# The first norm of an attention and expert layer, taken batch by batch instead of in two halves

## The chip, the cores and the metric

The kernel runs on one core of a Trainium2 chip. The core has TensorE (matrix products, PE in the profile), VectorE (DVE), ScalarE (ACT), GpSimd (POOL) and SyncE (SP, which here only issues transfers); 16 DMA engines move data between HBM and the on-chip memory. The engines run their own instruction lists side by side and meet at semaphores. The metric is the device time of one execution in microseconds; less is better.

## The reference

Input x has 8 batches of 256 rows of 256 features, in f32. All of it is normed first, and both parts of the layer work on that normed x:

```python
xn = _layernorm(x, axis=-1)
s = _L0_attn_ref(xn, g_norm, Wq, Wkv, Wout, g_out)
g = _silu(_L0_ffn_ref(xn, Wr, router_bias, affinity, te_W1, te_b1, te_W2, te_b2, Wg, Wu, Wd, Sg, Su, Sd))
x = x + s * g

def _layernorm(x, axis=-1, eps=1e-05):
    m = jnp.mean(x, axis=axis, keepdims=True)
    v = jnp.var(x, axis=axis, keepdims=True)
    return (x - m) / jnp.sqrt(v + eps)
```

The attention part norms again, projects to 16 heads of 128 with one shared key and value head, l2-norms queries and keys, takes a softmax and projects back. The expert part takes a mean per batch through a small network to a task distribution, adds it to router logits (64 experts), sends each row to its top 4 experts (hidden size 64, SiLU gate), adds two shared experts with hidden size 256 each, and its SiLU multiplies the attention part.

## The kernel before, in words

All 2048 rows lie in `x_sb` as 16 tiles of 128 rows (128 partitions, one row of 256 features each); a batch is two tiles (TT = 2, B = 8). The program is in blocks; within a block each engine has its list, written by hand, and the order in it is the order in which the engine works. The change touches the start of the first block, which prepares everything: the first norm, the transposes of the normed rows, the router logits, the task, the top 4, the ranks and slots of the tokens, and, spread between these, the shared experts. Blocks for the routed experts and for the attention follow.

The start goes as follows.

- SyncE issues eight loads of x, one per batch (L296). The first four count up the semaphore `x_loaded0`, the last four `x_loaded1`. Then it issues the shared weights `sh_raw` (L297), later two stores of the normed rows to HBM (`xn_rows`, L302), one for each half, each issued after the norms of that half and followed by a wait until it has landed, and then the attention weights `wa_raw` (L305).
- ScalarE issues 13 loads of small constants, among them `ident` and the router weights `wr_sb`, which TensorE needs first.
- VectorE (L505 to L539) waits for the first four loads and takes the moments of tiles 0 to 7: `bn_stats` for each tile (L512), `bn_aggr` for each (L515), one add of epsilon for all eight variances (L518, `var_eps`). Then the same for tiles 8 to 15 with the second semaphore. Then it norms the 16 tiles in place (L522), the first eight after the first root, the others after the second, and counts `xn_ready` at the end of each batch.
- GpSimd takes the root: `pow(var_eps, -0.5)` for the eight columns of a half (L371), and later a third one, `again` (L373), for the variance that the attention's own norm needs.
- TensorE transposes each batch when it is normed (L389, into `ps_xn`), and one step behind multiplies the previous batch with the router weights (L397, into `ps_sg`). ScalarE copies the transposed batch to `xn_t` (L332) and the logits (L336). After the eighth batch TensorE goes on with the product for the task (L405), the shared experts' gate and up products (L418, L428) and the rest.
- ScalarE waits for both stores of the normed rows before its first SiLU (L357). GpSimd gathers rows for the experts from `xn_rows` (L289) when the tokens of the slots are known.

Of the kernel before, what the change touches and what calls it, by code (L numbers as in the profile page):

```python
# [16 lines left out]
ALU = mybir.AluOpType  # L17
# [4 lines left out]
EPS = 1e-5  # L22
# [5 lines left out]
def build(nc, x, w_attn, g_norm, g_out, wr_t, r_bias, aff_rows, w1_t, b1, w2_t, b2, w_expert, w_shared, ident_in, tri_in, iota_in, out):  # L28
    B, N, D = x.shape
# [10 lines left out]
    TT = N // P  # L40
    KC = D // P
    TILES = TOK // P
# [8 lines left out]
    x_rows = x.rearrange("b (t p) d -> p (b t) d", p=P)  # L51
# [5 lines left out]
    with ExitStack() as whole:  # L57
        def sem(name):
            return whole.enter_context(nc.semaphore(name))

        def sbuf(ctx, name, shape, dt=F32):
            return ctx.enter_context(nc.sbuf_tensor(name, shape, dt))
# [4 lines left out]
        def bcast(a, shape):  # L67
            return a.to_broadcast(shape)


        x_sb = sbuf(whole, "x_sb", [P, TILES, D])
# [87 lines left out]
        meanvar = sbuf(prep, "meanvar", [P, TILES, 2])  # L159
        var_eps = sbuf(prep, "var_eps", [P, TILES])  # L160
        rstd = sbuf(prep, "rstd", [P, TILES])
# [52 lines left out]
        SH = SHC // P  # L214
        STEPS = B * SH // 2

        x_loaded = [sem(f"x_loaded{k}") for k in range(2)]
        const_loaded = sem("const_loaded")
        turn_loaded = sem("turn_loaded")
        half_set = sem("half_set")  # L220
# [1 line left out]
        var_ready = sem("var_ready")  # L222
        rstd_ready = sem("rstd_ready")
        xn_ready = sem("xn_ready")
# [53 lines left out]
        def of_batch(b, n):  # L278

            return slice(b * n, (b + 1) * n)  # L280

        def load_experts(sp, d):
            _, experts_of = nc.values_load_multi_w_load_instructions(owners[0:1, 2 * d:2 * d + 2], engines=(mybir.EngineType.SP,), min_val=0, max_val=E - 1)
            for k, e in enumerate(experts_of):
                sp.dma_start(we[:, d % RING, k, :], w_expert[bass.ds(e, 1)].rearrange("e p n -> p (e n)")).then_inc(we_loaded[d % RING], 16)

        def load_rows(d):
            for k in range(2):
                nc.gpsimd.indirect_dma_start(x_in[:, d % WBUF, k, :], None, xn_rows,  # L289
                                             bass.IndirectOffsetOnAxis(token_of[:, 2 * d + k:2 * d + k + 1], 0)).then_inc(xe_loaded[d % WBUF], 16)  # L290

        with nc.Block() as block:
            @block.sync
            def _(sp):
                for b in range(B):
                    sp.dma_start(x_sb[:, b * TT:(b + 1) * TT, :], x_rows[:, b * TT:(b + 1) * TT, :]).then_inc(x_loaded[2 * b // B], 16)  # L296
                sp.dma_start(sh_raw[:, :], w_shared).then_inc(sh_loaded, 16)  # L297
                tiled = xn_rows.rearrange("(t p) d -> p t d", p=P)
                for k in range(2):
                    of = slice(k * TILES // 2, (k + 1) * TILES // 2)  # L300
                    sp.wait_ge(xn_ready, (k + 1) * B // 2)
                    sp.dma_start(tiled[:, of, :], x_sb[:, of, :]).then_inc(xn_stored, 16)  # L302
                    sp.wait_ge(xn_stored, 16 * (k + 1))
                sp.wait_ge(sh_loaded, 16)
                sp.dma_start(wa_raw[:, :], w_attn).then_inc(wa_loaded, 16)  # L305
                sp.wait_ge(owners_kept, 1)
                for d in range(RING):
                    load_experts(sp, d)
# [54 lines left out]
            @block.gpsimd  # L363
            def _(pool):
                nc.gpsimd.memset(half_row[:, :], -0.5).then_inc(half_set, 1)
                nc.gpsimd.memset(minus_half[:, :], -0.5).then_inc(half_set, 1)
                pool.wait_ge(half_set, 2)
                for k in range(2):
                    of = slice(k * TILES // 2, (k + 1) * TILES // 2)
                    pool.wait_ge(var_ready, k + 1)  # L370
                    nc.gpsimd.tensor_tensor(rstd[:, of], var_eps[:, of], half_row[:, of], ALU.pow).then_inc(rstd_ready, 1)  # L371
                pool.wait_ge(var_ready, 3)
                nc.gpsimd.tensor_tensor(again[:, :], var_again[:, :], half_row[:, :], ALU.pow)  # L373
                pool.wait_ge(tokens_kept, 1)
                for d in range(WBUF):
                    load_rows(d)
# [121 lines left out]
            def _(dve):  # L498
                chain = [0]

                def then(ins):
                    chain[0] += 1
                    ins.then_inc(ln_step, 1)
                    dve.wait_ge(ln_step, chain[0])

                nc.vector.memset(ones_b[:, :], 1.0).then_inc(tri_ready, 1)
                nc.vector.memset(before_b[:, 0, :], 0.0)
                HALF = TILES // 2

                def moments(tiles):  # L510
                    for t in tiles:
                        last = nc.vector.bn_stats(stats[:, t, :], x_sb[:, t, :])  # L512
                    then(last)
                    for t in tiles:
                        last = nc.vector.bn_aggr(meanvar[:, t, :], stats[:, t, :])  # L515
                    then(last)
                    of = slice(tiles[0], tiles[-1] + 1)
                    nc.vector.tensor_scalar(var_eps[:, of], meanvar[:, of, 1], EPS, None, ALU.add).then_inc(var_ready, 1)  # L518

                def normed(dst, tiles, ready):  # L520
                    for t in tiles:
                        last = nc.vector.tensor_scalar(dst[:, t, :], x_sb[:, t, :], meanvar[:, t, 0:1], rstd[:, t:t + 1], ALU.subtract, ALU.mult)  # L522
                        if t % TT == TT - 1:
                            last.then_inc(ready, 1)


                halves = [range(0, HALF), range(HALF, TILES)]
                for k in range(2):
                    dve.wait_ge(x_loaded[k], 16 * B // 2)
                    moments(halves[k])  # L530
                for k in range(2):
                    dve.wait_ge(rstd_ready, k + 1)
                    normed(x_sb, halves[k], xn_ready)
                then(nc.vector.reciprocal(var_back[:, :], var_eps[:, :]))
                then(nc.vector.tensor_tensor(var_norm[:, :], meanvar[:, :, 1], var_back[:, :], ALU.mult))
                nc.vector.tensor_scalar(var_again[:, :], var_norm[:, :], EPS, None, ALU.add).then_inc(var_ready, 1)
                dve.wait_ge(var_ready, 3)
                nc.vector.tensor_scalar(eps_q[:, :], var_again[:, :], L2_EPS / (SCALE * SCALE * SCALE), None, ALU.mult)
                nc.vector.tensor_scalar(eps_k[:, :], var_again[:, :], L2_EPS / SCALE, None, ALU.mult)  # L539

# [17 lines left out]
                for t in range(TT):  # L558
                    last = nc.vector.tensor_tensor(logits4[:, :, t, :], logits4[:, :, t, :], ps_dom, ALU.add)
# [14 lines left out]
                for t in range(TILES):  # L574
                    last = nc.vector.max(top[:, t, :], choice[:, t, :])
                then(last)
                shared_hid(1)
                for t in range(TILES):
                    last = nc.vector.max_index(top_at[:, t, :], top[:, t, :], choice[:, t, :])
# [4 lines left out]
                for k in range(TOPK):  # L584
                    last = nc.vector.tensor_tensor(hit[k], bcast(iota_bf[:, :].unsqueeze(1), [P, TILES, E]),
                                                   bcast(top_b[:, :, k].unsqueeze(2), [P, TILES, E]), ALU.is_equal)
# [4 lines left out]
                for k in range(2):  # L591
                    last = nc.vector.tensor_tensor(mask_part[k], hit[2 * k], hit[2 * k + 1], ALU.add)
# [11 lines left out]
                for g in range(1, TILES // RUN):  # L604
                    last = nc.vector.tensor_tensor(inner[:, g, :, :], inner[:, g, :, :],
                                                   bcast(inner[:, g - 1, RUN - 1, :].unsqueeze(1), [P, RUN, E]), ALU.add)
# [18 lines left out]
                for k in range(0, TOPK, 2):  # L625
                    for i in range(2):
                        last = nc.vector.tensor_tensor(part[i], hit[k + i], choice[:, :, :], ALU.mult)
                    then(last)
                    shared_hid(5 + k // 2)
                    for i in range(2):  # L630
                        last = nc.vector.tensor_reduce(slot_f[:, :, k + i], part[i], AX_X, ALU.add)
# [10 lines left out]
                for t in range(TILES):  # L642
                    if t >= HOTS:
                        dve.wait_ge(hots_used, t - HOTS + 1)
                    for k in range(TOPK):
                        nc.vector.tensor_scalar(at_place[:, t % HOTS, k, :], iota_h[:, :], place_f[:, t, k:k + 1], None, ALU.is_equal)
                        last = nc.vector.tensor_scalar(in_block[:, t % HOTS, k, :], iota_h[:, :], block_f[:, t, k:k + 1], token_id[:, t:t + 1], ALU.is_equal, ALU.mult)
# [839 lines left out]
```

## Time and profile before

| | us |
|---|---|
| median of 3 runs | 799.59 |
| lowest and highest run | 796.78, 805.3 |
| the profiled execution's own time | 797.65 |
| its span in the trace | 795.9 |
| TensorE busy | 719.0 (90%) |
| VectorE busy | 626.7 (79%) |
| GpSimd busy | 474.1 (60%) |
| ScalarE busy | 438.5 (55%) |

The span is from the first to the last instruction of the profiled execution; the execution's own time lies 1.75 us above it. Busy time is the time in which at least one instruction of an engine runs. In the timeline an instruction's idle time before it and what ended that stands in brackets; merged rows give the time from the first start to the last end. A matmul of f32 stands as several instructions.

### The profile page before, as it was taken

To read this page: it belongs to the slowest core of one execution; us is meant where nothing else is said; L and a number is where in the kernel's file an instruction comes from. 1 tells how busy PE (TensorE), PEld (TensorE's weight loads), DVE (VectorE), ACT (ScalarE), POOL (GpSimd) and SP (SyncE) were. 2 spreads that over 40 slices of the span, in tenths; PEclk is the share of its full clock that TensorE was granted. 3 is DMA by queue.
4 is the path that set the end of the run, shared out by engine and by line. 5 is a ranking of instruction groups with operands and counts; after the bars stand their busy time and mean duration, and the time that the engine had idled before them with its cause. 6 is when DMAs were issued, how large, how long until landed. Compare 5 with 4: busy or idle time off the path is not lost. (4 is left out here: it accounts for less than half of the span.)

```text
span 795.9 us, 17101 instructions
## 1 busy us (share of the span) xinstructions
PE 719.0 (90%) x5543; PEld 634.4 (80%) x5543; DVE 626.7 (79%) x1249; ACT 438.5 (55%) x1127; POOL 474.1 (60%) x418
## 2 busy tenths in 40 slices
PE   1999799889999995799999999999999999999993
PEld 1877687878888894688888888888888888888873
DVE  5178781698666674589898998998998998898895
ACT  1620111634444452677776776777776776777761
POOL 1100003777777761676776777776786786777771
PEclk9999899999999997899999999999999999999998
DMA  6800611699999971121122222222222222221211
GB/s 217 327 4 21 181 58 53 220 323 319 380 374 355 358 259 67 34 60 60 50 74 61 67 71 56 60 73 57 63 71 61 64 65 56 79 60 53 79 54 66
DMA packets 58213, 99.74 MB, mean 125 GB/s; under 512 B 10000, under 2 KB 35344, under 8 KB 57904
## 3 DMA queue, kind: packets, MB, share of 16 engines
q1 hardware_dynamic: 37696, 56.51, 22.3%
q0 software_dynamic: 9216, 25.18, 10.3%
q10 hardware_dynamic: 11248, 17.41, 5.9%
q8 instruction: 26, 0.43, 0.2%
q14 instruction: 27, 0.22, 0.1%
HBM read 77.96 MB, written 21.10 MB: 124 GB/s over the span
## 5 line engine op out<-in xcount | busy, mean ns | idle before, releaser
L289 POOL DMA_INDIRECT x_in<-xn_rows,token_of x128 | 126.4, 988 | 132.5 <-DVE token_of L659 93.9
L1388 POOL TENSOR_TENSOR pair_lo<-pair_f,pair_hi 128x512 fp32r<-128x512 f32 x64 | 89.6, 1400 | 68.7 <-ACT pair_hi L1240 68.7
L1331 DVE TENSOR_TENSOR w_lo<-w_f,w_hi 128x1024 fp32r<-128x1024 f32 x64 | 114.1, 1783 | 3.9 <-ACT w_hi L1218 3.9
L1210 ACT ACTIVATE w_f<-ps_s 128x1024 f32<-128x1024 f32 x64 | 65.7, 1027 | 88.8 <-PE ps_s L1070 88.8
L1400 POOL TENSOR_TENSOR q_scale<-q_var,minus_half 128x4 f32<-128x4 f32 x64 | 75.3, 1176 | 29.9 <-DVE q_var L1350 28.4
L1385 POOL TENSOR_TENSOR pair_f<-w_f 128x512 f32<-128x512 f32 x64 | 83.3, 1301 | 4.1 <-ACT w_f L1210 2.3
L826 DVE TENSOR_TENSOR he<-ps_gu,gate_e 64x256 f32<-64x256 f32 x128 | 54.6, 427 | 36.8 <-ACT gate_e L762 35.1
L1068 PE MATMUL ps_q<-wa_hi,xs_hi 128*128 128x256 f32 x256 | 77.6, 303 | 0.0
L1374 POOL DMA_INDIRECT sh_raw<-slot_y,slots x64 | 68.7, 1074 | 12.5 <-issue 12.5
L1338 DVE TENSOR_TENSOR ot_lo<-ot_f,ot_hi 128x512 fp32r<-128x512 f32 x64 | 74.7, 1167 | 1.4 <-ACT ot_hi L1234 1.4
L746 PE MATMUL ps_y<-we,he 128*128 128x128 f32 x512 | 68.9, 278 | 6.7 <-DVE he L826 6.6
L757 ACT ACTIVATE xe<-ps_x 128x512 f32<-128x512 f32 x64 | 38.1, 597 | 66.4 <-PE ps_x L723 66.3
L1173 PE MATMUL ps_acc<-wa_hi,ot_hi 128*128 128x256 f32 x256 | 70.9, 277 | 2.8 <-DVE ot_lo L1338 2.8
L1070 PE MATMUL ps_q<-wa_hi,xs_lo 128*128 128x256 f32 x256 | 72.9, 285 | 0.0
L1069 PE MATMUL ps_q<-wa_lo,xs_hi 128*128 128x256 f32 x256 | 72.9, 285 | 0.0
L1175 PE MATMUL ps_acc<-wa_hi,ot_lo 128*128 128x256 f32 x256 | 70.8, 276 | 0.0
L1174 PE MATMUL ps_acc<-wa_lo,ot_hi 128*128 128x256 f32 x256 | 70.7, 276 | 0.0
L1253 ACT ACTIVATE q_sq<-ps_q 128x128 f32<-128x128 f32 x256 | 66.7, 279 | 7.0 <-PE ps_q L1070 7.0
L746 PEld LDWEIGHTS ps_y<-we,he 128*128 128x128 f32 x512 | 62.2, 192 | 9.0 <-DVE he L826 9.0
L1218 ACT ACTIVATE w_hi<-w_f 128x1024 fp32r<-128x1024 f32 x64 | 67.9, 1061 | 2.3
L735 PE MATMUL ps_gu<-xe,we 128*128 128x128 f32 x512 | 67.7, 275 | 0.2 <-ACT xe L757 0.2
L1311 DVE TENSOR_TENSOR q_norm<-ps_q,q_scale 128x512 f32<-128x512 f32 x64 | 43.9, 687 | 26.7 <-POOL q_scale L1400 26.6
(203 smaller groups left out, 2076.4 us busy)
## 6 DMA issues: line engine op xcount, KB each, us to landing
we<-w_expert SPq DMA_DIRECT2D x128, 192.0 KB, 4.3
slot_y<-y_out ACTq DMA_DIRECT2D x64, 256.0 KB, 4.8
rec_b<-rec_line SPq DMA_DIRECT2D x64, 256.0 KB, 3.2
wa_raw<-w_attn SPq DMA_DIRECT2D x1, 4352.0 KB, 13.8
x_sb<-x SPq DMA_DIRECT2D x8, 256.0 KB, 5.7
xn_rows<-x_sb SPq DMA_DIRECT2D x2, 1024.0 KB, 4.6
x_in<-xn_rows,token_of POOLq DMA_INDIRECT x128
x_back<-x SPq DMA_DIRECT2D x8, 256.0 KB, 3.6
```

The lines of the kernel that those rows point to most:

```text
L289: nc.gpsimd.indirect_dma_start(x_in[:, d % WBUF, k, :], None, xn_rows, bass.IndirectOffsetOnAxis(token_of[:, 2 * d + k:2 * d + k + 1], 0)) ...
L746: last = nc.tensor.matmul(ps_y[n][:, k, h * DW:(h + 1) * DW], he[:, n, h, cols], we[:, w, k, DOWN:WE], start=True, stop=True)
L1068: nc.tensor.matmul(dst, l_hi, r_hi, start=start, stop=False)
L1069: nc.tensor.matmul(dst, l_hi, r_lo, start=False, stop=False)
L1070: return nc.tensor.matmul(dst, l_lo, r_hi, start=False, stop=stop)
L1173: nc.tensor.matmul(ps_acc[:, t, :], ot_hi[:, i, cols], wo_hi[:, head, :], start=begin, stop=False, skip_group_check=True)
L1175: last = nc.tensor.matmul(ps_acc[:, t, :], ot_lo[:, i, cols], wo_hi[:, head, :], start=False, stop=end, skip_group_check=True)
L1331: nc.vector.tensor_tensor(w_lo[:, i, :, :], w_f[:, :, :], w_hi[:, i, :, :].bitcast(F32), ALU.subtract).then_inc(w_lo_ready, 1)
L1338: nc.vector.tensor_tensor(ot_lo[:, hp % 2, :], ot_f[:, :], ot_hi[:, hp % 2, :].bitcast(F32), ALU.subtract).then_inc(ot_lo_ready, 1)
L1385: nc.gpsimd.tensor_tensor(pair_f[:, :], w_f[:, 0, :], w_f[:, 1, :], ALU.add).then_inc(pair_ready, 1)
L1388: nc.gpsimd.tensor_tensor(pair_lo[:, :], pair_f[:, :], pair_hi[:, :].bitcast(F32), ALU.subtract).then_inc(pair_lo_ready, 1)
L1400: nc.gpsimd.tensor_tensor(q_scale[:, :], q_var[:, :], minus_half[:, 0:4], ALU.pow).then_inc(qscale_ready, 1)
```

## The change

The loads of x get a semaphore each. VectorE takes the moments of batch 0, and then for each batch the moments of the next one followed by the norm of this one. GpSimd takes a root of two columns per batch instead of two of eight. The code of the other engines is the same; numbers on the semaphores `var_ready` follow the new count.

```diff
-        x_loaded = [sem(f"x_loaded{k}") for k in range(2)]
+        x_loaded = [sem(f"x_loaded{b}") for b in range(B)]
...
                 for b in range(B):
-                    sp.dma_start(x_sb[:, b * TT:(b + 1) * TT, :], x_rows[:, b * TT:(b + 1) * TT, :]).then_inc(x_loaded[2 * b // B], 16)
+                    sp.dma_start(x_sb[:, b * TT:(b + 1) * TT, :], x_rows[:, b * TT:(b + 1) * TT, :]).then_inc(x_loaded[b], 16)
...
-                for k in range(2):
-                    of = slice(k * TILES // 2, (k + 1) * TILES // 2)
-                    pool.wait_ge(var_ready, k + 1)
+                for b in range(B):
+                    of = of_batch(b, TT)
+                    pool.wait_ge(var_ready, b + 1)
                     nc.gpsimd.tensor_tensor(rstd[:, of], var_eps[:, of], half_row[:, of], ALU.pow).then_inc(rstd_ready, 1)
-                pool.wait_ge(var_ready, 3)
+                pool.wait_ge(var_ready, B + 1)
...
-                HALF = TILES // 2
-
-                def moments(tiles):
+
+                def moments(b):
+                    tiles = range(b * TT, (b + 1) * TT)
+                    dve.wait_ge(x_loaded[b], 16)
                     for t in tiles:
                         last = nc.vector.bn_stats(stats[:, t, :], x_sb[:, t, :])
                     then(last)
                     for t in tiles:
                         last = nc.vector.bn_aggr(meanvar[:, t, :], stats[:, t, :])
                     then(last)
-                    of = slice(tiles[0], tiles[-1] + 1)
-                    nc.vector.tensor_scalar(var_eps[:, of], meanvar[:, of, 1], EPS, None, ALU.add).then_inc(var_ready, 1)
-
-                def normed(dst, tiles, ready):
-                    for t in tiles:
-                        last = nc.vector.tensor_scalar(dst[:, t, :], x_sb[:, t, :], meanvar[:, t, 0:1], rstd[:, t:t + 1], ALU.subtract, ALU.mult)
-                        if t % TT == TT - 1:
-                            last.then_inc(ready, 1)
-
-
-                halves = [range(0, HALF), range(HALF, TILES)]
-                for k in range(2):
-                    dve.wait_ge(x_loaded[k], 16 * B // 2)
-                    moments(halves[k])
-                for k in range(2):
-                    dve.wait_ge(rstd_ready, k + 1)
-                    normed(x_sb, halves[k], xn_ready)
+                    nc.vector.tensor_scalar(var_eps[:, of_batch(b, TT)], meanvar[:, of_batch(b, TT), 1], EPS, None, ALU.add).then_inc(var_ready, 1)
+
+                def normed(b):
+                    dve.wait_ge(rstd_ready, b + 1)
+                    for t in range(b * TT, (b + 1) * TT):
+                        last = nc.vector.tensor_scalar(x_sb[:, t, :], x_sb[:, t, :], meanvar[:, t, 0:1], rstd[:, t:t + 1], ALU.subtract, ALU.mult)
+                    last.then_inc(xn_ready, 1)
+
+
+                moments(0)
+                for b in range(B):
+                    if b + 1 < B:
+                        moments(b + 1)
+                    normed(b)
                 then(nc.vector.reciprocal(var_back[:, :], var_eps[:, :]))
```

VectorE at its start, as the kernel before has it, from the first statistics to the last norm (`stats`, `meanvar`, `var_eps` and `rstd` are the steps of the norm of `x_sb`; what an instruction waits for stands in brackets):

```order
L512 BN_STATS stats<-x_sb 128x6 [waits x_loaded0]
L512 BN_STATS stats<-x_sb 128x6 x7
L515 BN_AGGR meanvar<-stats 128x2 [waits ln_step]
L515 BN_AGGR meanvar<-stats 128x2 x7
L518 TENSOR_SCALAR var_eps<-meanvar 128x8 [waits ln_step]
L512 BN_STATS stats<-x_sb 128x6 [waits x_loaded1]
L522 TENSOR_SCALAR x_sb<-x_sb,meanvar,rstd 128x256 [waits rstd_ready]
L522 TENSOR_SCALAR x_sb<-x_sb,meanvar,rstd 128x256 x7
```

And VectorE at the same place in the changed kernel, from the first statistics to the norm of batch 0 and the first statistics of batch 2:

```order
L513 BN_STATS stats<-x_sb 128x6 [waits x_loaded0]
L513 BN_STATS stats<-x_sb 128x6
L516 BN_AGGR meanvar<-stats 128x2 [waits ln_step]
L516 BN_AGGR meanvar<-stats 128x2
L518 TENSOR_SCALAR var_eps<-meanvar 128x2 [waits ln_step]
L513 BN_STATS stats<-x_sb 128x6 [waits x_loaded1]
L513 BN_STATS stats<-x_sb 128x6
L516 BN_AGGR meanvar<-stats 128x2 [waits ln_step]
L518 TENSOR_SCALAR var_eps<-meanvar 128x2 [waits ln_step]
L523 TENSOR_SCALAR x_sb<-x_sb,meanvar,rstd 128x256 [waits rstd_ready]
L523 TENSOR_SCALAR x_sb<-x_sb,meanvar,rstd 128x256
L513 BN_STATS stats<-x_sb 128x6 [waits x_loaded2]
```

The norm of two tiles moved ahead of the statistics of all later batches but one; before, all 16 statistics stood ahead of the first norm.

GpSimd's first computing instructions, one piece of the difference (- before, + changed):

```order
 L365 MEMSET half_row 128x16
 L366 MEMSET minus_half 128x8
 L371 ISA
-L371 TENSOR_TENSOR rstd<-var_eps,half_row 128x8 x2
+L371 TENSOR_TENSOR rstd<-var_eps,half_row 128x2 x8
 L373 TENSOR_TENSOR again<-var_again,half_row 128x16
```

Nothing moved past the roots; they became eight smaller ones, each with its own wait for `var_ready`.

## Rows read from the trace of the kernel before

**Rows 1.** The page's slices: TensorE busy, its granted clock, DMA, in tenths

```profile
PE   1999799889999995799999999999999999999993
...
PEclk9999899999999997899999999999999999999998
DMA  6800611699999971121122222222222222221211
```

**Rows 2.** Timeline, start of VectorE, ScalarE, GpSimd: start us, us, engine, line, operation

```profile
8.17 2.71 DVE L512 BATCH_NORM_STATS2 stats<-x_sb 128x6 f32<-128x256 f32 x8 [7.13 <-DMA x_sb<-x]
8.33 1.28 ACT L332 ACT_TABLE_LOAD   x1 [8.33 <-issue]
10.91 0.64 DVE L515 BATCH_NORM_AGGREGATE meanvar<-stats 128x2 f32<-128x6 f32 x8
11.59 0.17 DVE L518 TENSOR_SCALAR var_eps<-meanvar 128x8 f32<-128x8 f32 x1
11.91 1.65 POOL L371 TENSOR_TENSOR rstd<-var_eps,half_row 128x8 f32<-128x8 f32 x1 [11.03 <-DVE var_eps L518]
12.84 2.71 DVE L512 BATCH_NORM_STATS2 stats<-x_sb 128x6 f32<-128x256 f32 x8 [1.08 <-DMA x_sb<-x]
...
16.34 5.25 DVE L522 TENSOR_SCALAR x_sb<-x_sb,meanvar,rstd 128x256 f32<-128x256 f32 x16
...
18.35 0.38 ACT L332 ACTIVATE xn_t<-ps_xn 128x256 f32<-128x256 f32 x1 [8.74 <-PE ps_xn L389]
```

**Rows 3.** Timeline of TensorE alone, 17 to 33 us

```profile
17.22 1.94 PE L389 MATMUL ps_xn<-ident,x_sb 128*128 128x128 f32 x8 [17.22 <-DVE x_sb L522]
19.24 1.97 PE L397 MATMUL ps_sg<-wr_sb,xn_t 128*128 128x64 f32 x8
21.00 1.06 PE L389 MATMUL ps_xn<-ident,x_sb 128*128 128x128 f32 x4
...
25.91 1.06 PE L389 MATMUL ps_xn<-ident,x_sb 128*128 128x128 f32 x4
...
27.72 0.61 PE L389 MATMUL ps_xn<-ident,x_sb 128*128 128x128 f32 x4
...
30.29 0.61 PE L389 MATMUL ps_xn<-ident,x_sb 128*128 128x128 f32 x4
...
32.77 0.45 PE L405 MATMUL ps_small<-x_sum,w_sb 128*128 128x8 f32 x3
```

**Rows 4.** Busy us by engine (x instructions), granted clock, DMA share, GB/s

```profile
14.00:16.00 2.00, 0.00 (x0) 0.00 (x0) 1.97 (x11) 0.00 (x0) 0.00 (x0) 1.00 0.52 174
...
19.00:27.00 8.00, 7.92 (x39) 7.76 (x39) 3.69 (x16) 3.53 (x17) 2.90 (x1) 1.00 0.69 232
```

**Rows 5.** Issues of transfers: count, KB, us to landing (issued 0.73, 4.30, 1.67)

```profile
x_sb<-x SPq DMA_DIRECT2D x1, 256.0 KB, 3.4
...
x_sb<-x SPq DMA_DIRECT2D x1, 256.0 KB, 8.5
...
wr_sb<-wr_t ACTq DMA_DIRECT2D x1, 64.0 KB, 4.1
```

**Rows 6.** By line: durations in ns, min/median/max, first and last start

```profile
L1393 POOL TENSOR_TENSOR k_scale<-k_var,minus_half x8: 725/726/728, 314.8 to 715.7; 128x2 f32<-128x2 f32 x8
...
L1018 POOL TENSOR_TENSOR o_rstd<-o_var,minus_half x8: 726/1176/1181, 412.4 to 789.7; 128x2 f32<-128x2 f32 x8
...
L522 DVE TENSOR_SCALAR x_sb<-x_sb,meanvar,rstd x16: 401/404/407, 16.3 to 21.2; 128x256 f32<-128x256 f32 x16
```

**Rows 7.** The stores' time to landing, the first SiLU, the first gather

```profile
xn_rows<-x_sb SPq DMA_DIRECT2D x2, 1024.0 KB, 4.6
...
40.57 0.60 ACT L357 ACTIVATE gate_s<-ps_sg 128x512 f32<-128x512 f32 x1
...
119.05 1.16 POOL L289 DMA_INDIRECT x_in<-xn_rows,token_of  x1 [93.90 <-DVE token_of L659]
```

**Rows 8.** Timeline of TensorE, one group of the shared experts

```profile
86.56 3.73 PE L418 MATMUL ps_sg<-xn_t,sh_raw 128*128 128x256 f32 x8
```

More of the change, by code:

```diff
@@ L536, in _ @@
                 nc.vector.tensor_scalar(var_again[:, :], var_norm[:, :], EPS, None, ALU.add).then_inc(var_ready, 1)
-                dve.wait_ge(var_ready, 3)
+                dve.wait_ge(var_ready, B + 1)
                 nc.vector.tensor_scalar(eps_q[:, :], var_again[:, :], L2_EPS / (SCALE * SCALE * SCALE), None, ALU.mult)
```

## The prediction

> **What bounds the kernel now.** I read the page's slices first, 19.9 us each [rows 1]: TensorE stands at 9 tenths or more in nearly all, and at 1 in the first. Then the start in order of time [rows 2]. VectorE waits until 8.17 us for four of the eight loads of x, takes the moments of half the tiles (until 11.76), waits again for the other four (12.84), takes their moments, and only at 16.34 begins to norm. The root of the first half, which GpSimd had at 13.56 (11.91 plus 1.65), lies unused for 2.8 us. TensorE's own rows until 33 us come next [rows 3]: the first transpose is at 17.22, and once it runs, the 16 norms (5.25 us, so 0.66 us per batch, [rows 2]) come faster than TensorE takes a batch, 2.45 us (21.00 to 25.91 for two). So up to 17.2 us everything waits for the first norm, and after it TensorE paces the loop. Between the transposes at 25.91 and those at 27.72 the same four go from 1.06 to 0.61 us, and a batch from 2.45 to 1.28 (27.72 to 30.29 for two). I read this as the step from 1.2 to 2.4 GHz, at about 27.2 us, although the granted clock already reads 1.00 in the slow stretch [rows 4]. The loop's end is the start of the next product, 32.77.
>
> **The loads.** Each load of x has its own row with its time to landing; the first and the last of the eight are shown [rows 5]: 0.73 + 3.4 = 4.1 us and 4.30 + 8.5 = 12.8 us. The six between land at 5.0, 6.1, 8.2, 8.3, 9.9 and 10.8. With a semaphore per load VectorE starts at about 4.3 (4.1 and a small lag), not at 8.17. The loads are issued as before, at no cost.
>
> **VectorE's work per batch.** Eight statistics take 2.71 us, so two take 0.75 (spacing 0.33 to 0.34, and a tail); eight aggregates take 0.64, so two take 0.23; the epsilon add takes 0.17 [rows 2]. With the two gaps between them that is 1.2 us less 0.05, so 1.15 per batch; two norms take 0.66. Before, the eight batches cost 3.6 + 3.6 + 5.25 = 12.4 us; now 8 x 1.81 = 14.5. The smaller groups cost about 2 us more, on an engine that starts 3.9 us earlier. In front of norm b now stands the wait for load b+1, with norm b, all later moments and, through them, TensorE queued behind it. It costs nothing where the load is down: moments of batch 3 come at about 9 us and its load at 8.2, those of batch 7 at about 16.3 and its load at 12.8; the others have more room, batch 1 included (5.0 against 5.45).
>
> **The roots.** Two roots of 8 columns become eight of 2. Two rows have that very form: `k_scale` 726 ns and `o_rstd` 1176 ns (median) [rows 6]. From the epsilon add to GpSimd's start are 0.15 us [rows 2]; I allow as much back. A root is thus 1.0 to 1.5 us away; I take 1.2, nearer the first, since both are followed by a VectorE wait but the start has less other work. The next batch's moments and the norm before cover 1.81 us of it: no cost in batches 1 to 6, and up to 1.5 us per batch if that cover were gone. Root 0 has only moments above it (1.15: stall 0 to 0.35), root 7 only a norm (0.66: stall 0.4 to 0.8).
>
> So the batches are normed at 4.3 + 1.15 + 1.81 = 7.3 us, then 9.1, 10.9, 12.7, 14.5, 16.3, 18.1, and the last, with its stall, at 19.3. Before, they were from 17.2 to 21.6.
>
> **TensorE and ScalarE.** The router weights are down by 1.67 + 4.1 = 5.8 us [rows 5], so the transposes of batch 0 run at 7.4. Their copies can't: ScalarE issues constant loads until 8.3 and then loads its table until 9.61 [rows 2]. That lay under the wait for the norm; now it is what is late next. Copies at 9.61, and the first logits 0.89 us later (18.35 to 19.24 before, [rows 2, 3]): 10.5. The transposes of batch 1 stand ahead of them and are done at about 10.2, so 10.5 holds. From the first logits to the loop's end took 32.77 - 19.24 = 13.53 us [rows 3]; with the same slow stretch, 10.5 + 13.5 = 24.0. Batches arrive every 1.81 us, faster than 2.45, and the last transposes come at 21.5, after 19.3: no stall of VectorE's reaches TensorE. **The loop ends 8.7 us earlier.** If the slow stretch counts from the very first transposes (10 us, not 8 from the first logits), one batch more is fast and the saving is 9.2; I take 8.7, since TensorE now has two holes of 0.3 to 0.8 us near its start.
>
> **What is behind.** The chain of task, logits, top-k, ranks and tokens runs on TensorE, VectorE and ScalarE in turns until the first gather at 119.05 [rows 7]; nothing in it is due at a fixed time. Transfers: the first store of normed rows, behind the fourth norm, is issued at 12.8; the engines are busy with the shared weights until about 15.6 (52% of 14 to 16 us, [rows 4]), so it lands by 12.8 + 4.6 + 2.8 = 20.2; the second by 24.8 [rows 7]. SyncE's load of `wa_raw` is queued behind both, so it moves 3.4 us less than the rest (before, 19.04 + 4.6 + 4.6 = 28.2 against 24.8), but its first reader stands in the expert part, after the gather: nothing. ScalarE waits for both stores ahead of the first SiLU, due at 40.57 - 8.7 = 31.9 [rows 7]: 7 us of room. In the expert part DMA is at 9 tenths for six slices [rows 1], but it is fed by the gathers, so it moves as a whole.
>
> **Sum.** 797.65 us (the profiled execution, its span 795.9 with 1.75 around it) - 8.7 = 789.0 us. The median of the runs shown is 1.9 us higher, so against it 799.6 - 8.7 = 790.9 us.
>
> **The clock and the skill.** The rows show the slow stretch from TensorE's first work on. The Trainium skill (TensorE: Matmul & The Clock Gate, Part 1) says that the throttled state is the default and activity releases it. By that the stretch moves with the work, and the sum is 789.0; with a rise at a fixed moment it would be rival 2's, 793.2. No row here shows which.
>
> **Rivals.**
> 1. *Clock early.* If the clock rises as soon as TensorE's work is steady, VectorE paces the loop: last transposes at 19.4, plus 32.77 - 30.29 = 2.48 [rows 3], end 21.9, a saving of 10.9: 788.7. Against it: before, the rows stay slow from the first logits at 19.24 to 27.2.
> 2. *Clock late.* If it rises at 27.2 us whatever runs before, the last transposes are at 12.3 + 5 x 2.45 = 24.5, the end at 28.3, a saving of 4.5: 795.1.
> 3. *The engines block each other.* Root b now runs beside norm b-1. If a norm waits out a whole root (0.73 to 1.18, [rows 6]), a batch takes 2.76, the last is ready at 26.6, the end is 29.2, a saving of 3.6: 796.0. Against it: VectorE's 16 norms took 401 to 407 ns [rows 6], and the second root began beside the first of them. The Trainium skill (Advanced Engine Details and Errata, VectorE Performance Modes) says that GpSimd and VectorE's two-port instructions block each other; where it held for these norms, this rival would be the forecast, and the row disagrees.
> 4. *Given back behind.* The loop saves, but later pauses fall otherwise and the clock with them. A group of eight matmuls of 256 columns took 3.73 us at 86.56 against 1.9 elsewhere [rows 8], and the clock's line is below 9 in slices 5, 16 and 17 [rows 1]; a slow stretch of 5 to 8 us more costs half of it, 2.5 to 4: 793.5 to 795. One less: 787 to 788.5.
> 5. *Slower.* The sparse early feed keeps TensorE at 1.2 GHz past the loop, and each group of eight costs 1.8 us more: five groups eat the 8.7, more than nine make the kernel 1% slower (807). It decides only if the clock is still low some 20 us after the loop. Against it: no hole of over 0.8 us in TensorE's work is forecast.
>
> **How the numbers follow.** Forecast (saving 8 to 9.5) 0.56; early 0.10; late 0.09; blocking 0.05; given back 0.15; slower 0.05. The runs shown spread over 8.5 us, so a median carries 1 to 2 us of its own. The low end is the early clock, 788.7, less that and one slow stretch: 785.5. The high end is the blocking, 796.0, plus 1: 797. A measurement can tell about 1% from no change, here 791.6 us. The forecast sits 0.7 us under it, so 0.6 of its chance falls there, with the early clock and a third of the fourth case: faster 0.50. Slower by over 1%, 0.04; same 0.46.
>
> **What would show it.** Statistics of batch 0 at 4.3 us, pairs of norms every 1.8, first transposes at 7.4, first copy at 9.6 right behind the table load, transposes 2 to 4 spaced 2.45, the product after the loop at 24, the first gather at 110.4, the rest alike. I am wrong if norms wait for roots in the middle batches (rival 3), if transposes are spaced 1.8 (rival 1), if matmuls stay slow until 27 us (rival 2), or if the gather is early but the end is not (rival 4).

## The result and the profile after

| | before | changed |
|---|---|---|
| median of 12 runs, us | 798.63 | 791.18 |
| lowest and highest | 795.87, 805.3 | 786.31, 799.4 |
| profiled execution | 797.65 | 790.55 |
| its span | 795.9 | 788.8 |

The ratio is 0.9878, 95% interval 0.9846 to 0.9909: 1.2% faster. The medians of all twelve runs differ by 7.5 us (0.9%); the forecast was 790.9 us, 8.7 us less than before. The ratios in this document leave out runs more than 1.5% above the fastest of the same kernel (here 799.4 and 798.58, below two of ten runs with the loads alone, four of twelve with 56 spare products in the kernel before, and one of the kernel before beside them), although nothing in the traces or runs shows that these were disturbed. Timed a second time, beside two of the experiments, the changed kernel had 788.76 us against 799.62, a ratio of 0.9859 (0.9805 to 0.9914).

The start in order of time, the changed kernel (start us, us, engine, line, operation); it answers to [rows 2]:

```profile
3.62 0.75 DVE L513 BATCH_NORM_STATS2 stats<-x_sb 128x6 f32<-128x256 f32 x2 [2.59 <-DMA x_sb<-x]
...
4.69 0.17 DVE L518 TENSOR_SCALAR var_eps<-meanvar 128x2 f32<-128x2 f32 x1
4.99 0.75 DVE L513 BATCH_NORM_STATS2 stats<-x_sb 128x6 f32<-128x256 f32 x2
5.01 0.71 POOL L371 TENSOR_TENSOR rstd<-var_eps,half_row 128x2 f32<-128x2 f32 x1 [4.12 <-DVE var_eps L518]
...
6.14 0.73 DVE L523 TENSOR_SCALAR x_sb<-x_sb,meanvar,rstd 128x256 f32<-128x256 f32 x2
...
7.37 0.75 DVE L513 BATCH_NORM_STATS2 stats<-x_sb 128x6 f32<-128x256 f32 x2 [0.51 <-DMA x_sb<-x]
...
8.52 0.73 DVE L523 TENSOR_SCALAR x_sb<-x_sb,meanvar,rstd 128x256 f32<-128x256 f32 x2
...
9.04 1.28 ACT L332 ACT_TABLE_LOAD   x1 [9.04 <-issue]
...
10.31 0.73 DVE L523 TENSOR_SCALAR x_sb<-x_sb,meanvar,rstd 128x256 f32<-128x256 f32 x2
10.33 0.38 ACT L332 ACTIVATE xn_t<-ps_xn 128x256 f32<-128x256 f32 x1
...
12.09 0.73 DVE L523 TENSOR_SCALAR x_sb<-x_sb,meanvar,rstd 128x256 f32<-128x256 f32 x2
...
18.44 0.73 DVE L523 TENSOR_SCALAR x_sb<-x_sb,meanvar,rstd 128x256 f32<-128x256 f32 x2 [0.27 <-POOL rstd L371]
```

VectorE starts 4.6 us earlier, when the first load is down, and norms a batch every 1.79 us (10.31 to 12.09). It waits once for a load (0.51 us, batch 2) and once for a root (0.27 us, the last batch). ScalarE's first copy stands right behind its table load, 2.2 us after the transposes of batch 0 end (8.09).

TensorE alone, the changed kernel; it answers to [rows 3]:

```profile
7.01 1.08 PE L389 MATMUL ps_xn<-ident,x_sb 128*128 128x128 f32 x4 [7.01 <-DVE x_sb L523]
...
9.31 1.12 PE L389 MATMUL ps_xn<-ident,x_sb 128*128 128x128 f32 x4 [1.21 <-DVE x_sb L523]
...
11.22 1.97 PE L397 MATMUL ps_sg<-wr_sb,xn_t 128*128 128x64 f32 x8 [0.80 <-ACT xn_t L332]
...
12.98 1.06 PE L389 MATMUL ps_xn<-ident,x_sb 128*128 128x128 f32 x4
...
15.44 1.06 PE L389 MATMUL ps_xn<-ident,x_sb 128*128 128x128 f32 x4
...
16.29 1.20 PE L397 MATMUL ps_sg<-wr_sb,xn_t 128*128 128x64 f32 x8
...
17.33 0.61 PE L389 MATMUL ps_xn<-ident,x_sb 128*128 128x128 f32 x4
...
23.66 0.56 PE L405 MATMUL ps_small<-x_sum,w_sb 128*128 128x8 f32 x4
```

TensorE has two holes near its start, 1.21 and 0.80 us. The pace is again 2.45 us per batch, then 1.28; the step to the fast rate is inside the eight matmuls at 16.29 (1.20 us, between 1.81 and 1.00). The loop ends at 23.66, 9.1 us earlier than the 32.77 of [rows 3].

The roots and norms of the changed kernel by line (ns, min/median/max), to [rows 6]; the load of x issued first, to [rows 5]; the first gather and the first SiLU, to [rows 7]:

```profile
L371 POOL TENSOR_TENSOR rstd<-var_eps,half_row x8: 708/789/794, 5.0 to 17.6; 128x2 f32<-128x2 f32 x8
```

```profile
L523 DVE TENSOR_SCALAR x_sb<-x_sb,meanvar,rstd x16: 405/408/414, 6.1 to 18.8; 128x256 f32<-128x256 f32 x16
```

```profile
x_sb<-x SPq DMA_DIRECT2D x1, 256.0 KB, 2.9
```

```profile
109.35 1.16 POOL L289 DMA_INDIRECT x_in<-xn_rows,token_of  x1 [86.61 <-DVE token_of L657]
```

```profile
31.46 0.60 ACT L357 ACTIVATE gate_s<-ps_sg 128x512 f32<-128x512 f32 x1
```

The gain can be followed down the program: 9.1 us at the loop's end, 9.7 at the first gather, 9.7 at the first transposes of the expert part (139.8, now 130.1), 8.1 at the first transposes of the attention part (318.7, now 310.6), 7.1 at the span's end. The later slow stretches are alike in the two: 11.09 and 10.74 us of TensorE work at a granted clock of 0.66 in the 20 us around the start of the attention part.

```profile
304.00:324.00 20.00, 11.09 (x54) 10.13 (x53) 5.72 (x27) 5.42 (x23) 3.07 (x4) 0.66 0.09 33
```

```profile
296.00:316.00 20.00, 10.74 (x48) 9.67 (x48) 5.67 (x27) 5.76 (x23) 3.40 (x4) 0.66 0.09 34
```

(Busy us of TensorE, its weight loads, VectorE, ScalarE, GpSimd with instructions, granted clock, DMA share, GB/s; first before, then changed.)

### The profile page after: what moved, and what is told of

Its sections match the earlier page's. It is cut to its first block and busy times, and to the rows that moved or that the text cites. A ratio compares the mean times of both kernels' runs of the same rounds, so it can differ in the third digit from the quotient of the medians.

```text
span 788.8 us, 17112 instructions
## 1 busy us (share of the span) xinstructions
PE 718.0 (91%) x5542; PEld 633.8 (80%) x5543; DVE 628.9 (80%) x1255; ACT 438.4 (56%) x1127; POOL 477.3 (61%) x424
## 3 DMA queue, kind: packets, MB, share of 16 engines
q1 hardware_dynamic: 37696, 56.51, 21.6%
```

## The experiments

Below, "the loop's end" is the start of L405's product, as in the prediction. The ratios are to the kernel before, run on the same chip.

**Loads alone.** The kernel before with eight semaphores; VectorE's order is the old one.

```diff
-                    dve.wait_ge(x_loaded[k], 16 * B // 2)
...
                     for t in tiles:
+                        if t % TT == 0:
+                            dve.wait_ge(x_loaded[t // TT], 16)
```

> The kernel before with one semaphore for each load of x and nothing else: VectorE still takes the moments of eight tiles, then of the other eight, then norms, but its statistics wait load by load. If the gain of the change is that the first norm comes earlier (my theory), little is won here: the first statistics start at about 3.6 us instead of 8.2, the first epsilon add waits for load 4 (8.2) and ends near 9.9 instead of 11.76, the second waits for load 8 (12.8) and ends near 14.5 instead of 16.44, the first norm starts at 14.5, 1.8 us earlier, and the loop ends 1.8 us earlier, at 31.0. If the loads were the whole gain (rival), the loop would end near the 23.7 of the changed kernel.

Measured: ratio 0.9968 (0.9934 to 1.0002). The first norm starts at 13.43, 2.9 us earlier than in the kernel before:

```profile
13.35 0.17 DVE L520 TENSOR_SCALAR var_eps<-meanvar 128x8 f32<-128x8 f32 x1
13.43 5.25 DVE L524 TENSOR_SCALAR x_sb<-x_sb,meanvar,rstd 128x256 f32<-128x256 f32 x16
```

The loads came somewhat earlier here than I had them (13.43, not 14.5). The loop ended at 28.57, more than 2.9 us ahead of 32.77, since the matmuls were fast from 21.4 on, 7.1 us after the first transposes and not 10. By the ratio the loads are about a quarter of the gain (2.6 of 9.7 us, with an interval from 0 to 5.3; the medians of all runs, 797.88 and 799.96, differ by 2.1), not all of it.

**Order alone.** The changed kernel with the two old semaphores.

```diff
-                    dve.wait_ge(x_loaded[b], 16)
+                    dve.wait_ge(x_loaded[2 * b // B], 16 * B // 2)
```

> The changed kernel with the two semaphores of before for the loads, so batch by batch but starting at 8.2 us. My theory: statistics at 8.2, first norm at 10.6, first transposes at 11.4, TensorE paces from there as before (12.4 to 13.5 us from first logits, or 16.65 from the first transposes, as in the changed kernel's trace), wait for the second four loads hidden but for about 0 to 0.5 us: loop end at 27 to 28, so 5 to 6 us earlier than before and 3.5 to 4.5 later than the changed kernel. If the clock rose at a fixed moment (rival 2), the loop would end at 23.7 plus the full 4.4 us or less, with the step at 16.9 us as in the changed kernel.

Measured: ratio 0.9912 (0.9878 to 0.9947), so 7 us (4.2 to 9.8) or some three quarters of the gain, where 5 to 6 were expected. The first norm is at 9.72 and not at 10.6, since the first four loads were down at 7.43:

```profile
9.72 0.73 DVE L523 TENSOR_SCALAR x_sb<-x_sb,meanvar,rstd 128x256 f32<-128x256 f32 x2
```

The profiled execution disagrees with its own median: it took 799.81 us, with the loop's end at 31.22 and the matmuls slow throughout it, as the next product shows too (3.76 us, where the changed kernel's trace has 1.97). TensorE alone in that execution:

```profile
10.59 1.09 PE L389 MATMUL ps_xn<-ident,x_sb 128*128 128x128 f32 x4 [10.59 <-DVE x_sb L523]
...
31.22 0.97 PE L405 MATMUL ps_small<-x_sum,w_sb 128*128 128x8 f32 x4
32.04 3.76 PE L418 MATMUL ps_sg<-xn_t,sh_raw 128*128 128x256 f32 x8
```

So the step came neither at a fixed moment nor 8 or 10 us after TensorE's first work.

**The changed kernel again**, and **the kernel before again**, both unchanged.

> The changed kernel once more, unchanged, for the length of the slow stretch alone. In the traces so far it lasted from the first transposes 10.0 us (before), 9.9 (changed), 7.1 (loads only), over 24 (order only). If it is set by the program, it is 9.9 us again and the loop ends at 23.7; if it varies from execution to execution, as I now think, it ends anywhere between 7 and 24 us after the first transposes and the loop between 22 and 27.

> The kernel before once more, unchanged, for the length of its slow stretch. In the changed kernel it lasted 9.9 us after the first transposes in one execution and over 24 in another. Theory: it varies in the kernel before in the same way, so its loop ends anywhere between 30 and 39 us (32.8 in the first trace) while VectorE's and GpSimd's rows stay where they were within 0.5 us. Rival: the kernel before, which feeds TensorE without holes, always gets the clock up after 10 us and ends at 32.8; then part of the changed kernel's gain is lost to its holes.

Measured: 795.11 us with the loop's end at 29.23, and 806.44 us with the loop's end at 37.09. VectorE's rows stand within 0.7 us of where they were (the first norm of the kernel before at 16.01 and 16.34, the last norms of the changed kernel at 17.77 and 18.44); the matmuls are slow through the whole loop in both, and beyond it. The changed kernel's second execution, TensorE:

```profile
6.94 1.09 PE L389 MATMUL ps_xn<-ident,x_sb 128*128 128x128 f32 x4 [6.94 <-DVE x_sb L523]
...
29.23 0.97 PE L405 MATMUL ps_small<-x_sum,w_sb 128*128 128x8 f32 x4
30.05 3.76 PE L418 MATMUL ps_sg<-xn_t,sh_raw 128*128 128x256 f32 x8
```

And that of the kernel before:

```profile
16.89 1.94 PE L389 MATMUL ps_xn<-ident,x_sb 128*128 128x128 f32 x8 [16.89 <-DVE x_sb L522]
...
37.09 0.97 PE L405 MATMUL ps_small<-x_sum,w_sb 128*128 128x8 f32 x4
37.91 3.76 PE L418 MATMUL ps_sg<-xn_t,sh_raw 128*128 128x256 f32 x8
```

The rise can be dated closely. In every trace the first record of the granted clock begins where the matmuls' spacing halves (from 0.21 to 0.11 us in the loop): at 27.0 in the kernel before and 46.5 in its second execution, at 16.7 in the changed kernel, 34.3 in its second and 18.7 in its timed run below. Ahead of that record there is none, and the views print 1.00. Counted from the first transposes, the slow stretch is thus 9.8 and 29.6 us in the kernel before and 9.7, 27.3 and 11.8 in the changed one. It differs from execution to execution of the same program, and each kernel shows a short and a long one.

**Spare products in the changed kernel.** `warm` is a bf16 tile of ones that VectorE sets first; the result in `ps_small` is overwritten later.

```diff
+                pe.wait_ge(warm_set, 1)
+                for _ in range(20):
+                    nc.tensor.matmul(ps_small[:, :], warm[:, 0:P], warm[:, :], start=True, stop=True)
                 pe.wait_ge(turn_loaded, 32)
```

> The changed kernel with 20 spare bf16 products of 512 columns on TensorE from about 1.2 us on, into a bank that is overwritten later. Theory: the slow stretch begins with TensorE's first work, so it starts 5.8 us earlier and ends near 11 us instead of 16.9; then VectorE paces the loop (1.79 us per batch, last norm at 19.1) and the loop ends at about 21.7, 2 us earlier than in the changed kernel. The clock at a fixed moment (rival) leaves the step at 16.9 and the loop's end at 23.7. If only the transposes and logits themselves count, also 23.7.

Measured: ratio 0.9865 (0.9826 to 0.9904), which can't be told from the changed kernel's; loop's end at 26.79, not 21.7. The expectation failed, and the rows say how:

```profile
1.45 7.00 PE L404 MATMUL ps_small<-warm 128*128 128x512 bf16 x20 [1.45 <-DVE warm L511]
8.28 1.13 PE L391 MATMUL ps_xn<-ident,x_sb 128*128 128x128 f32 x8
12.06 1.10 PE L399 MATMUL ps_sg<-wr_sb,xn_t 128*128 128x64 f32 x8 [2.65 <-ACT xn_t L334]
13.01 0.70 PE L391 MATMUL ps_xn<-ident,x_sb 128*128 128x128 f32 x4
13.51 1.81 PE L399 MATMUL ps_sg<-wr_sb,xn_t 128*128 128x64 f32 x8
```

```profile
14.00:23.00 9.00, 9.00 (x46) 9.00 (x46) 5.31 (x24) 4.22 (x20) 4.77 (x4) 0.50 0.68 233
```

The spare products did bring the fast rate (eight transposes in 1.13 us at 8.28), then TensorE stood idle 2.65 us for ScalarE's copies, and at about 13.4 it fell: 1.06 and 1.81 us again, now with a granted clock of 0.50, which is 1.2 GHz. It rose at 23.6. This row also shows how the start is to be read: the same 1.81 us stand there with 1.00, where the trace has no record of the clock yet.

**Spare products in the kernel before**, 56 of them.

> The kernel before with 56 spare bf16 products of 512 columns on TensorE from about 1.2 us until 15 to 17.5. Theory: the clock is high when the first norm comes, the loop runs at 1.28 us per batch from the start and ends at 17.2 + 8 x 1.28 + 1 = 28.5 us instead of 32.8; the kernel is 4 us faster than before (0.5%). If the clock rises at a fixed moment near 27 us, nothing changes (32.8). Together with the warmed changed kernel it says how much of the 9.1 us is the earlier norm and how much the hidden slow stretch: 28.5 - 21.7 = 6.8 us would be left.

Measured: ratio 0.9953 (0.9914 to 0.9993), but the median of all twelve runs, 800.59 us, is that of the kernel before (799.96): no gain is shown, and the expectation of 4 us failed. In the profiled execution TensorE was idle 2.40 us before the first transposes, fast for the first of them only, at 0.50 from 18.1 to 31.7, and the loop ended at 34.97, not 28.5. An idle time stood between the spare products and the loop, as above.

```profile
17.57 1.67 PE L391 MATMUL ps_xn<-ident,x_sb 128*128 128x128 f32 x8 [2.40 <-DVE x_sb L528]
...
34.97 0.56 PE L410 MATMUL ps_small<-x_sum,w_sb 128*128 128x8 f32 x4
```

**Constants moved.** Eleven of ScalarE's thirteen loads go to SyncE, behind the shared weights.

```diff
                 sp.dma_start(sh_raw[:, :], w_shared).then_inc(sh_loaded, 16)
+                sp.dma_start(g_col[:, :], g_norm).then_inc(const_loaded, 16)
+                sp.dma_start(w1_sb[:, :, :], w1_t.rearrange("(c p) e -> p c e", p=P)).then_inc(const_loaded, 16)
...
-                act.dma_start(w1_sb[:, :, :], w1_t.rearrange("(c p) e -> p c e", p=P)).then_inc(const_loaded, 16)
```

> The changed kernel, with the eleven constant loads that ScalarE issues besides ident and the router weights issued by SyncE behind the shared weights. Theory: the copies of batch 0 wait for ScalarE's issues and table load, not for the norm, so they now start right after the transposes (8.1 us instead of 10.33), the first logits come when the transposes of batch 1 are done (about 10.2 instead of 11.2), and the loop ends 0.8 to 1 us earlier with the same slow stretch. The loads of x, which share the engines with those constants, may land a little earlier too. The whole kernel: 0.5 to 1.5 us faster than the changed one, which a measurement can't tell. Rival: the issues were only slow because VectorE was at work, and SyncE's first store is delayed by them: no gain or 1 us lost.

Measured: ratio 0.9876 (0.9838 to 0.9915). ScalarE's first copy is at 7.85 us and the first logits at 9.33, 1.9 us earlier; the slow stretch lasted 12.3 us in this execution, and the loop ended at 23.71. What was won in the start can't be told in the time.

**Constants moved and 18 spare products**, run twice.

> The same with 18 spare bf16 products on TensorE from 1.45 us on. With 20 of them in the changed kernel the clock was up at about 6.6 us, then TensorE stood idle for 2.65 us (9.4 to 12.06) for ScalarE's copies, and from 13.2 to 24 us the matmuls were slow again. Theory: the idle time dropped the clock; with the constants moved it shrinks to under 1 us, the clock stays high, VectorE paces the loop at 1.79 us per batch, and the loop ends at 21 to 21.5 us, 2.2 to 2.7 earlier than in the changed kernel. Rival: the loop's own f32 transposes and narrow products don't keep the clock up, whatever stands before them; then it falls again near 13 us and the loop ends at 24 or later.

> The kernel with constants moved and 18 spare products, timed beside the changed one. Its loop ended at 21.3 us against 23.7 and 29.2 in two executions of the changed kernel. Theory: it is 2.4 to 8 us ahead of it at the loop's end, some 3 to 4 us (0.4 to 0.5%) faster in the median, and its trace shows the high clock from the first transposes on again. Rival: the clock was up by luck; then this trace shows a slow stretch in the loop.

Measured: ratios 0.9863 (0.9828 to 0.9898) and 0.9818 (0.9772 to 0.9864); medians 787.25 and 786.24 us. The loop ended at 21.31 and 21.23. TensorE in the first of them:

```profile
7.80 0.60 PE L393 MATMUL ps_xn<-ident,x_sb 128*128 128x128 f32 x4
8.57 0.66 PE L393 MATMUL ps_xn<-ident,x_sb 128*128 128x128 f32 x4 [0.16 <-DVE x_sb L531]
9.33 1.10 PE L401 MATMUL ps_sg<-wr_sb,xn_t 128*128 128x64 f32 x8
...
12.14 0.66 PE L393 MATMUL ps_xn<-ident,x_sb 128*128 128x128 f32 x4 [0.29 <-DVE x_sb L531]
...
13.93 0.66 PE L393 MATMUL ps_xn<-ident,x_sb 128*128 128x128 f32 x4 [0.29 <-DVE x_sb L531]
...
21.31 0.56 PE L412 MATMUL ps_small<-x_sum,w_sb 128*128 128x8 f32 x4
```

The fast rate holds from the first transposes on, TensorE waits 0.29 us for most norms, and VectorE paces the loop at 1.79 us: the forecast's rival 1, made to happen. The runs of this kernel spread over 4.8 us in the first timing (784.2 to 789.0) and 2.8 us in the second (784.57 to 787.38), where the changed kernel's spread over 9.0 beside the second (786.34 to 795.37) and those with the constants moved alone over 5.9 beside the first (785.34 to 791.25). In the median it is 2.5 us ahead of the changed kernel on the same chip (788.76), where 3 to 4 were expected; the two intervals, 0.9772 to 0.9864 and 0.9805 to 0.9914, overlap, so the size of that is open. So is the share of the spare products: with the constants moved alone the median was 788.64 us beside the first timing's 787.25. The timed run of the changed kernel:

> The changed kernel, timed beside the others of this call. Theory: 0.988 of before, 788 to 791 us, with its executions spread over some 8 us because the slow stretch is drawn anew in each.

Measured: median 788.76 us, spread 9.0; the profiled execution took 789.7 us, with the loop's end at 24.44.

**The kernel before with 66 spare products**, which end where the first norms begin.

> The kernel before with 66 spare products instead of 56, so that they end at about 17.3 us, where the first norm is. With 56 TensorE stood idle 2.4 us, and the clock was up for the first transposes only and low again from 18.5 to 32. Theory: without that hole it stays up, the loop takes 1.28 us per batch and ends at 28.5 us; against the 21.3 us of the warmed changed kernel the earlier norm alone is then worth 7.2 us. Rival: the clock falls again although TensorE has no hole, and the loop ends at 33 or later.

Measured: ratio 0.9942 (0.9912 to 0.9972), spread 793.0 to 798.85.

```profile
1.45 15.95 PE L404 MATMUL ps_small<-warm 128*128 128x512 bf16 x65 [1.45 <-DVE warm L511]
17.93 1.21 PE L391 MATMUL ps_xn<-ident,x_sb 128*128 128x128 f32 x8 [0.52 <-DVE x_sb L528]
...
29.32 0.56 PE L410 MATMUL ps_small<-x_sum,w_sb 128*128 128x8 f32 x4
```

With a hole of 0.52 us instead of 2.40 the rate stays up (1.21 us for the eight transposes, and 0.61 for each four after). The loop ends at 29.3. With the high clock from the first transposes on in both kernels, the earlier norm is worth 29.3 - 21.2 = 8.1 us at the loop's end, of which 0.7 are this execution's late loads (its norms began at 17.05, not 16.34). The medians of the two, timed together, are 795.32 and 786.24 us, 9.1 apart. What the moved constants share in it was not measured apart.

**Roots taken twice** in the changed kernel.

> The changed kernel with each root taken twice, the first time into a spare tile (nothing else changes). A root takes 0.79 us beside VectorE's work; two take 1.5 to 1.6 and the answer is 1.75 us away. Theory: the next moments and the norm before cover 1.79 us, so the norms stay 1.79 us apart except the last, which comes 0.8 us later; TensorE, slower than that, doesn't notice and the loop's end moves only by the clock. If the cover was thinner than I think (the rival), the norms are 2.3 us or more apart.

Measured: 793.01 us in one execution. The norms are still 1.79 us apart (8.13, 9.92, 11.70); the first waits 0.25 us and the last 0.93 for its root, where it was 0 and 0.27. The cover is as thick as the prediction had it. The loop ended at 27.02, because the slow stretch lasted 17.7 us, and not because of the roots.

**All profiled executions together** (us). Behind the loop's end the program takes 763 to 769 us:

| kernel | first transposes | slow stretch | loop's end | time | time less loop's end | of that at the low clock |
|---|---|---|---|---|---|---|
| before | 17.2 | 9.8 | 32.8 | 797.65 | 764.9 | 24.7 |
| before again | 16.9 | 29.6 | 37.1 | 806.44 | 769.3 | 40.5 |
| loads alone | 14.3 | 7.1 | 28.6 | 791.81 | 763.2 | 24.5 |
| order alone | 10.6 | 25.4 | 31.2 | 799.81 | 768.6 | 39.8 |
| changed | 7.0 | 9.7 | 23.7 | 790.55 | 766.9 | 31.4 |
| changed again | 6.9 | 27.3 | 29.2 | 795.11 | 765.9 | 30.2 |
| changed, timed | 6.9 | 11.8 | 24.4 | 789.7 | 765.3 | 25.1 |
| roots twice | 7.2 | 17.7 | 27.0 | 793.01 | 766.0 | 29.0 |
| changed, 20 spare products | 8.3 | 13.4 to 23.6 | 26.8 | 791.27 | 764.5 | 21.7 |
| before, 56 spare products | 17.6 | 18.1 to 31.7 | 35.0 | 799.59 | 764.6 | 25.4 |
| constants moved | 6.7 | 12.3 | 23.7 | 786.96 | 763.3 | 22.0 |
| moved and spare products | 7.8 | none | 21.3 | 784.2 | 762.9 | 21.6 |
| the same again | 7.8 | none | 21.2 | 784.57 | 763.3 | 22.0 |
| before, 66 spare products | 17.9 | none | 29.3 | 793.0 | 763.7 | 22.0 |

The stretch is counted from the first transposes to the first record of the granted clock; where spare products had brought the rate up and it fell again, its start and end are given. The last column adds up the records of 0.50 behind the loop's end and, in three executions, the 4.8 to 9.4 us by which the stretch outlasts the loop. The loop's end varies over 16 us, what follows it over 6.4, and the latter goes with the last column: 21.6 us at the low clock and 762.9 at one end, 40.5 and 769.3 at the other, about 0.3 us of time for each microsecond. No run isolates that as the cause.

## Why the prediction was right

The forecast was 790.9 us and the measurement 791.18, and the mechanism is the forecast one: the earlier norm starts TensorE's loop earlier, and ScalarE is what is late next. That the two times lie 0.3 us apart is partly luck. The saving was put at 8.7 us from a base of 799.6; the twelve runs put the base at 798.63 and the saving at 7.5 us by the medians and 9.7 by the ratio. By its own steps:

- *VectorE's work per batch*: 1.81 us forecast, 1.79 measured; the norms took 408 ns beside the roots. Right.
- *The roots*: 0.73 to 1.18 us as bounds, 0.79 measured, hidden in batches 1 to 6; the last stalled 0.27 (forecast 0.4 to 0.8), and no stall reached TensorE's pace. Right, and the doubled roots show the cover. Rival 3, the engines blocking each other, is out. On this point the rule of the Trainium skill (Advanced Engine Details and Errata, VectorE Performance Modes) does not show in these norms, 405 to 414 ns beside eight roots against 401 to 407 in the kernel before. Whether they are instructions of the kind that the rule is about, no run here shows.
- *The loads*: VectorE started at 3.62, not 4.3, because the first load took 2.9 us to land where it had taken 3.4. Batch 2 waited 0.51 us for its load, where I had none; through the norm of batch 1 behind it this made the first of TensorE's holes 1.21 us, where I had 0.3 to 0.8 (in the two other executions of the changed kernel it was 0.61). Neither reached the loop's end, since the first logits waited for ScalarE until 11.22.
- *ScalarE is what is late next*: right in kind, 0.7 us off in size (10.33, not 9.61). Its issues took longer than before (the constants were issued at 9.01, not 8.3); in the two other executions of the changed kernel the copy came at 10.14 and 9.98. With the constants moved the copy came at 7.85.
- *The slow stretch*: this is the term that was mis-sized. I took 8 us from the first logits; in the profiled execution it was 5.7 (11.22 to 16.9), which made good the 0.7 us lost on ScalarE and ended the loop at 23.66 instead of 24.0. That the two errors nearly cancelled is luck. The prediction gave the stretch one length with an early and a late rival; the nine executions without spare products show 7.1 to 29.6 us from the first transposes. A difference of two executions therefore says little (32.8 to 29.2 would have been 3.6 us, 37.1 to 23.7 would have been 13.4). The 8.1 us of the pair in which the clock was up lie between the differences of the medians, 7.5 in the first timing and 10.9 in the second.
- *Rivals 1 and 2*: the clock rose at no fixed moment (16.7, 18.7, 21.4, 24.9, 27.0 and 34.3 us, among others), so rival 2 is out as a rule, though single executions look like it or worse. Rival 1 was seen only where TensorE was at work before the first norm and had no hole of more than 0.3 us before the loop's pace.
- *Rivals 4 and 5*: the low clock did outlast the loop in one execution of the changed kernel, by 5.0 us, but also in one of the kernel before, by 9.4, so the early, sparse feed isn't shown to be its cause. Giving back behind the loop happened in part in the profiled pair, as the next step says.
- *What is behind*: the chain moved as a whole to the first gather (9.7 us), and the stores, `wa_raw` (issued at 23.94) and the first SiLU (31.46, forecast 31.9) had their room. Of the 9.7 us, 1.6 are missing at the start of the attention part and 2.6 at the end. This lies within the 6.4 us over which this part varies, and it goes with the clock: the changed kernel's profiled execution spent 31.4 us at the low clock behind its loop, the kernel before 24.7, and the other two executions of the changed kernel 25.1 and 30.2.

What stays open: what sets the length of the slow stretch within one program. In the kernel before, the order of the work, its pace and the holes in it were alike in two executions whose stretches were 9.8 and 29.6 us.

## What to carry to other kernels

Where a first pass over the inputs is all that every engine waits for, cut it into the pieces in which the next engine takes it, with a semaphore per load, and put the next piece's statistics between a piece and its root: it cost VectorE 2 us of work and ended the loop 8 us earlier. Then look for the engine that has meanwhile become late in the shadow of the old wait, here ScalarE with its constant loads and its table. Before a time is read from one trace of a start like this, compare several: here one kernel's loop ended at 23.7 and at 29.2 us. With the constant loads off ScalarE and 18 spare products on TensorE that ended without a hole before the real ones, it ended at 21.3 and 21.2; what either does alone for the time of the whole kernel is not shown.

## What the runs showed of the hardware

- From the start of the program on, 18 to 66 products of 128x512 in bf16 were slow (0.43 us each) until 4.4 to 6.6 us, 3 to 5 us after the first, and fast (0.22) from there in each of the five traces that had them. The f32 transposes and narrow products of the loop, which follow each other without idle time once the first logits are out, became fast 7.1 to 29.6 us after the first transposes in the nine traces without spare products.
- Idle times of 2.40 and 2.65 us after a fast stretch were followed, 0.5 and 1.3 us after their end, by a granted clock of 0.50 that lasted 13.7 and 10.2 us; idle times of up to 0.6 us in the loop were not, nor one of 1.51 us before the product at 32.3 in the second run with moved constants and spare products.
- The views print a granted clock of 1.00 from the start of a trace until its first record, also where the matmuls take the time of 1.2 GHz. In all fourteen traces that first record begins where the matmuls become fast.
